# Where the plan puts the first sum rounds of a pairwise-interaction kernel

## The edit

The list of batch sizes (4, 3, 3, 3, 3 rounds of each 16) becomes a batch of 3, with the last of each 16 taking up to 4. Where the next unit still needs a pair that has not been gathered by the plan's clock, the plan now puts in one sum round, if its two units stand at least one unit back, for the first six rounds only. Nothing is computed differently.

```diff
-    SUM_BATCHES = [4, 3, 3, 3, 3]
-    assert sum(SUM_BATCHES) == ROUNDS_A_Z
+    SUM_BATCH = 3
+    EARLY_LAG, EARLY_ROUNDS = 1, 6
...
-        now, units, rounds, pairs, others, batches, due, summed = 0.0, 0, 0, 0, 0, 0, 0, 0
+        now, units, rounds, pairs, others, due, summed = 0.0, 0, 0, 0, 0, 0, 0
+
+        def batch():
+
+            left = ROUNDS_A_Z - rounds % ROUNDS_A_Z
+            return left if left <= SUM_BATCH + 1 else SUM_BATCH
+
...
-                if units - SUM_LAG >= A_ROUND * (rounds + SUM_BATCHES[batches % len(SUM_BATCHES)]):
-                    for _ in range(SUM_BATCHES[batches % len(SUM_BATCHES)]):
+                if units - SUM_LAG >= A_ROUND * (rounds + batch()):
+                    for _ in range(batch()):
                         plan.append(("sum", rounds))
                         rounds += 1
                         now += ROUND
-                    batches += 1
 
                     if summed < due:
                         plan.append(("embedding sums", summed))
                         summed += 1
                         now += PAIR
+            elif rounds < EARLY_ROUNDS and units - EARLY_LAG >= A_ROUND * (rounds + 1):
+
+                plan.append(("sum", rounds))
+                rounds += 1
+                now += ROUND
             else:
                 now = max(now, FIRST + EVERY * (pairs + 1))
```

## The computation

```python
e = jnp.stack([tbl_0[ids[:, 0]], ..., tbl_31[ids[:, 31]]], axis=1)   # [1024, 32, 64]
II, JJ = np.triu_indices(32, k=1)                                    # 496 pairs
z = jnp.sum(e, axis=-1)
outer = jnp.einsum('bpd,pde,bpe->bp', e[:, II], kernels, e[:, JJ])
h = jnp.concatenate([z, outer, dense_ctx], axis=1)                   # [1024, 544]
h = jnp.maximum(h @ W_top1 + b_top1, 0.0)
h = jnp.maximum(h @ W_top2 + b_top2, 0.0)
y = h @ W_top3
```

## Baseline

| what | value |
|---|---|
| device time, median of 3 runs | 481.23 us (480.69 to 481.52) |
| profiled execution: its own time | 480.71 us |
| profiled execution: span | 478.9 us |
| TensorE matmul busy | 443.6 us (93%) |
| VectorE busy | 322.4 us (67%) |
| GpSimd busy | 242.3 us (51%) |
| ScalarE busy | 46.4 us (10%) |
| granted TensorE clock, mean | 0.996 |
| chain of waits that ended last | TensorE 45%, GpSimd 39%, issue 13%, DMA 2% |

### Profiler output for the unedited kernel

One profiled execution on the slowest core, in us unless ns is written; L12 is line 12 of the kernel. 1 busy time (PEld: TensorE's weight loads), 2 busy tenths in 40 slices (PEclk: granted clock), 3 DMA queues, 4 the chain that ended last, 5 costly groups with the idle time before them and its releaser, 6 DMA issues.

```text
span 478.9 us, 8131 instructions
## 1 busy us (share of the span) xinstructions
PE 443.6 (93%) x3328; PEld 255.9 (53%) x3328; DVE 322.4 (67%) x332; ACT 46.4 (10%) x104; POOL 242.3 (51%) x261
## 2 busy tenths in 40 slices
PE   0278999999999999999999999999999999999997
PEld 0154665646665556555656555665566556543432
DVE  1155888867887778787878878788768777831011
ACT  1101001110111011001111010010100000001101
POOL 6777777777777777777777777770000000000000
PEclk9998999999999999999999999999999999999999
DMA  4444453112223111111111111110000000000000
GB/s 159 115 126 146 117 156 85 27 28 51 70 49 92 29 28 27 29 26 29 27 27 29 26 29 27 27 29 2 1 0 1 1 1 1 2 0 0 1 0 0
DMA packets 12198, 19.42 MB, mean 41 GB/s; under 512 B 5089, under 2 KB 5217, under 8 KB 12162
## 3 DMA queue, kind: packets, MB, share of 16 engines
q0 software_dynamic: 8192, 8.40, 8.9%
q1 hardware_dynamic: 3682, 10.36, 6.7%
q10 hardware_dynamic: 288, 0.13, 0.2%
HBM read 18.88 MB, written 0.00 MB: 39 GB/s over the span
## 4 chain that ended last, share of the span: by engine, by line
PE 45%; POOL 39%; issue 13%; DMA 2%; DVE 0%; POOLq 0%
POOL x_nat L315 39%; PE t_ps L450 21%; PE z_ps L468 11%; PE t_ps L511 4%; PE t_ps L524 3%; PE t_ps L452 2%; PE xt_ps L511 2%; DMA x_nat<-in_tbl,ids_all 2%; PE xt_ps L430 1%; PE z_ps L511 1%; PE t_ps L504 0%; PE t_ps L535 0%; PE xt_ps L504 0%; DMA ids_all<-in_ids 0%; DVE k_sb L415 0%
## 5 line engine op out<-in xcount | busy, mean ns | idle before, releaser
L404 DVE TENSOR_TENSOR prod<-t_ps,x 128x1024 f32<-128x1024 f32 x240 | 278.6, 1215 | 73.3 <-PE t_ps L452 73.3
L315 POOL DMA_INDIRECT x_nat<-in_tbl,ids_all x256 | 241.8, 945 | 78.9 <-issue 76.8
L450 PE MATMUL t_ps<-x,k_sb 64*128 64x256 f32 x1024 | 254.7, 391 | 3.7 <-ACT x L342 1.9
L452 PE MATMUL t_ps<-x,k_sb 64*128 64x256 f32 x960 | 242.2, 394 | 0.0
L450 PEld LDWEIGHTS t_ps<-x,k_sb 64*128 64x128 f32 x1024 | 182.3, 189 | 57.7 <-issue 38.3
L452 PEld LDWEIGHTS t_ps<-x,k_sb 64*128 64x128 f32 x960 | 170.8, 189 | 0.0
L468 PE MATMUL z_ps<-prod,select 128*32 128x512 f32 x1024 | 118.2, 596 | 0.0
L468 PEld LDWEIGHTS z_ps<-prod,select 128*32 128x32 f32 x1024 | 29.2, 109 | 66.3 <-issue 45.7
L430 PE MATMUL xt_ps<-ident,x_nat 128*128 128x128 f32 x128 | 28.9, 309 | 27.3 <-DMA x_nat<-in_tbl,ids_all 23.7
L342 ACT COPY x<-xt_ps 128x256 f32<-128x256 f32 x64 | 23.8, 373 | 248.8 <-PE xt_ps L430 248.8
L430 PEld LDWEIGHTS xt_ps<-ident,x_nat 128*128 128x128 f32 x128 | 13.2, 145 | 61.9 <-DMA x_nat<-in_tbl,ids_all 31.9
(11 more groups left out here) (32 smaller groups left out, 41.8 us busy)
## 6 DMA issues: line engine op xcount, KB each, us to landing
k_sb<-in_kmat SPq DMA_DIRECT2D x16, 512.0 KB, 3.3
x_nat<-in_tbl,ids_all POOLq DMA_INDIRECT x256
w_sb<-in_w SPq DMA_DIRECT2D x4, 256.0 KB
w_sb<-in_w SPq DMA_DIRECT2D x1, 512.0 KB
w_sb<-in_w SPq DMA_DIRECT2D x2, 128.0 KB
z_sb<-in_dense_t SPq DMA_DIRECT2D x2, 64.0 KB, 4.1
ids_all<-in_ids ACTq DMA_DIRECT2D x1, 96.0 KB, 3.6
ids_all<-in_ids ACTq DMA_DIRECT2D x1, 32.0 KB, 1.7
```

The source lines that it names most:

```text
L315: nc.gpsimd.indirect_dma_start(x_nat[:, slot, c, D * r:D * r + D], None, tables[f], bass.IndirectOffsetOnAxis(ap=ids_all[:, at:at + 1], ax ...
L404: last = nc.vector.tensor_tensor(dst[:, :, at:at + n, :], src[:, :, at:at + n, :], xj, ALU.mult)
L450: nc.tensor.matmul(t_ps[:, s % T_SLOTS, j * W:j * W + W], k_sb[0:D, at], x2_of(b)[0:D, a, :], start=True, stop=True)
L452: last = nc.tensor.matmul(t_ps[:, s % T_SLOTS, HB + j * W:HB + j * W + W], k_sb[D:PART, at], second, start=True, stop=True)
```

## Measured

Change in run time: -0.40%.

The kernel after takes 478.96 us (median of 6 runs, 478.73 to 479.32); the kernel before, measured beside it, 480.78 us (480.67 to 481.52). The ratio is 0.9960, with a 95% interval of 0.9947 to 0.9972: 1.82 us faster. The profiled executions have spans of 478.9 us before and 477.4 us after.

What follows compares the result with a forecast made beforehand. TensorE bounds the kernel on average, but gathers pace it where the change acts. Three rounds of 0.91 us give 2.7 us, less some tenths: 481.2 - 2.6 = 478.6 us, range 477.4 to 480.4.

Steps and rivals of the forecast that it cites:

- the price of what was moved: Rounds moved from the busy stretch into TensorE's first waits: three at 0.91 us (3.64 / 4), 2.7 us gained.
- the last wait for a gather: At 303.80 us, TensorE idle for 0.44 us; after that only work sets the end, about three items fewer.
- Three rounds leave the busy stretch: Rounds 0, 1, 2 move into waits before pairs 4, 5, 6; rounds 3, 4 run where four ran: 2.7 us.
- The danger that single rounds cost near twice as much: Early stretch: matmuls ran slow in places (0.63 us at 35.31 us), so single rounds could delay pairs 4 to 7.
- the case against: Costly single rounds, and late batches 3 us ahead of last gathered pairs: gain lost, 0.5 us waits, 481.9 us; no own chance.
- Being early is lost, being ahead in work is kept: At each pair's gather wait in TensorE's fixed order, earliness is lost but units ahead are kept; 2.7 us reaches the end.
- Later batches only shift by two units, with the same size pattern.: Batches after the early stretch: moved by two units, sizes patterned as before; no separate size given.
- some tenths: Loss taken off the 2.7 us gain where a batch now falls just ahead of a late pair.

Runs made afterwards that it cites:

- the first four kernels: Kernels with new batch order but no early rounds, useless fill rounds, old later sizes, third block's embedding sums moved; the kernel before took 480.87 us beside them.

## Looking back

### Why the prediction was right, and where it was off

**The outcome and its cause.** The change makes the kernel 1.82 us faster (480.78 to 478.96 us), because rounds of sums are done while TensorE would wait for the first feature pairs. With these early rounds and the old sizes of all later batches, the kernel took 477.37 us against 480.87 us: 3.50 us less. With the new batch sizes and no early rounds it took 480.65 us, no measurable difference. The prediction said 478.6 us, within 477.4 to 480.4, for this reason, so its direction and its mechanism held. But the price of what was moved was too small, the new order of the later batches cost more than it allowed, and the last wait for a gather moved; the first two partly cancelled. There was some luck in the time as well: it was worked out as 481.2 less 2.6 us, and the kernel before, with more runs, came out at 480.78 us. The gain was 1.82 us where 2.6 was forecast.

**Three rounds leave the busy stretch.** Forecast, and seen: single rounds of 1.07, 1.06 and 1.07 us stand at 29.89, 33.76 and 37.58 us, and two in place of four at 43.88 us. The danger that single rounds cost near twice as much did not come. Two of the forecast's small sums do not come out: pair 7 was said to land at about 44.3 us, and 24.05 plus four steps of 5.0 us is 44.05; the case against was put at 481.9 us, and 481.2 plus 0.5 is 481.7. Neither bears on the forecast.

**Being early is lost, being ahead in work is kept.** This held. TensorE walks one fixed list, and each pair in it waits for a gather that comes every 5.0 us (four issues, 1.25 us apart). The Trainium skill, "PSUM — Partial Sum Buffer", section "Engine vs sequencer instructions", says that matmuls start and complete in program order; the trace agrees, since TensorE idles before a transpose (1.50 us ahead of 40.14 us) although a sum round further down the list had its inputs from 39.2 us on. With one early round in place of five and the old later sizes the gain was 1.06 us, with all five it was 3.50 us; the plan then has the late pair 62 one and three units further on than before. With the waits filled by rounds that save nothing, TensorE was as busy as after the change, pairs 4 and 5 were as late, and the time was 480.83 against 480.87 us. So neither the busy time nor the delay of the early pairs gained or cost anything here, only what work was done.

**The clock.** It was named only as a danger, since matmuls ran slow in places. It is not what gave the gain. The granted clock from 34 to 39 us was 0.66 before and 1.00 after, and it was 1.00 too with the useless rounds, at the time of the kernel before. The slow matmuls took 0.63 us where others took 0.38 us. The Trainium skill, "TensorE: Matmul & The Clock Gate", section "What's actually happening", names a cold rate of 1.2 GHz and a full one of 2.4 GHz; the matmuls' starts, 0.42 us apart at the one and 0.21 us at the other, agree. The TensorE busy time on the profile's page fell by 1.8 us, which is the very size of the gain, and the slow stretch looks like its source (eight steps of 0.42 us at 35 to 38 us before, of 0.21 us after: 1.7 us). But the kernel with the early rounds and the old sizes ran at a mean clock of 1.00 too, was 3.50 us faster than the kernel before, and had 443.5 us of busy time against 443.6 us: the busy time does not follow the gain, and what sets it was not worked out.

**The price of what was moved.** The sum took three rounds at 0.91 us, 2.7 us. Measured, the early rounds with the old sizes gave 3.50 us, so this term was too small by 0.8 us. The plan keeps the lead as three units at most late pairs. At pair 60 the kernel before and the one with the early rounds stand at the same time (308.84 us, and 308.77 us behind a wait for the gather), but up to its last transpose of a pair the first still has 12 units and 6 rounds to do, and the other 9 units and 6 rounds: 18.32 against 15.02 us. So three units cost 3.30 us there. Their bare matmuls are 2.58 us (three times 0.86), and the kernel before has two stalls inside runs of units (gaps of 0.41 us in place of 0.21 us, at 312.97 and 323.39 us) that the other does not have, another 0.4 us. The rest was not split. Part of the 3.50 us is therefore where the stalls fall and not the work that was moved.

**The step that failed: "Later batches only shift by two units, with the same size pattern."** The forecast allowed some tenths for it. The sizes follow the same pattern, but the places of the pairs and of the embedding sums within it do not, and the kernel with the new sizes gained 1.82 us where the one with the old sizes gained 3.50: 1.7 us are lost. The runs and traces show two things, which come from two comparisons and do not add up to the 1.7 us. First, the embedding sums of the third block now stand directly ahead of a pair, which waits 0.97 us for ScalarE to copy them out, at 252.99 us and behind the last wait for a gather (234.37 us). The kernel before has no such wait in that block. With those sums put ahead of their batch the kernel took 478.22 us, 0.74 us less, of which up to 0.34 us may be gathers that ran earlier in that kernel. The early rounds with the old sizes have this wait as well (at 256.34 us), so it is not what sets the two apart; there a gather is still waited for at 308.77 us, and the wait for ScalarE may have cost nothing, which no run tested. Second, TensorE stalls more within its runs of units: ten gaps of 0.40 us or more in place of 0.21 us between 235 and 324 us, three with the old sizes and seven before. About the same work took 2.1 us longer there than with the old sizes (91.04 against 88.96 us), and 1.8 us of it are these stalls. The likely reason is that VectorE, with 1.21 us a product against 0.86 us for the matmuls of a unit, frees the PSUM slots late. This second part is read from traces and was not isolated by a run, so how the 1.7 us divide stays open.

**Where the last wait for a gather stands.** The sum took the wait at 303.80 us as a fixed point. It was not: after the change the last one is at 234.37 us, and a stall behind it costs time, though not always in full: with the wait of 0.97 us at 252.99 us removed, the time fell by 0.74 us, and a gather was waited for again at 263.94 us (0.66 us). Ahead of it stalls are nearly free: with the first two blocks' embedding waits removed (0.97 us each, at 92 and 170 us) the kernel took 478.62 us, 0.34 us less and not 1.9 us. This would also explain why the new order cost nothing without the early rounds: there a gather was still waited for at 300.03 us (0.91 us) and at 319.28 us (0.23 us).

### What to carry to other kernels

When a fixed order waits for a steady stream of inputs, count work and not time: a filled wait gains what it removes from behind the last wait for the stream, and filling it with anything else gains nothing. Find that last wait before and after; a stall ahead of it is taken back by the next input, a stall behind it costs time until TensorE has caught up with the stream again, and a gain can move the point forward so that stalls which were free begin to cost. After such a change look again at what a reshuffled list has put next to each other, since here the new list kept only half of what the early rounds won with the old one.

### What the runs showed that was not expected

A slow clock of TensorE can be free. With the new sizes and no early rounds TensorE idled for 2.05 us ahead of 39.01 us, and its next three rounds took 4.31 us in place of 2.78 us; the kernel still took 480.65 us against 480.87 us. But the clock may not be free everywhere. With one early round, the three executions with a mean granted clock of 0.993 took 480.30 to 480.51 us and the eight others (0.996 and 1.00) 479.44 to 479.72 us; of the 21 executions of the kernel before beside the first four kernels, the four with 0.989 took 481.07 to 481.42 us, and sixteen of the other seventeen 480.62 to 480.95 us. Where those slower executions lost the time, no trace shows.

The granted clock does not show every slow stretch either: from 25 to 28 us it reads 1.00 in the kernels before and after, while the matmuls of both start 0.43 us apart.

The gathers themselves are not quite steady from profile to profile either: the last gather of pair 45 was issued between 231.36 and 231.89 us in kernels with the same list of gathers, a spread as large as some of the effects that were sought here.
